# Two numerator operations moved from VectorE to GpSimd, between the two halves of each chunk's row scatters

**Profiler page.** One profiled execution on the slowest core, in us unless ns is written; L12 is line 12 of the kernel. 1 busy time (PEld: TensorE's weight loads), 2 busy tenths in 40 slices (PEclk: granted clock), 3 DMA queues, 4 the chain that ended last, 5 costly groups with the idle time before them and its releaser, 6 DMA issues.

```text
span 380.9 us, 9109 instructions
## 1 busy us (share of the span) xinstructions
PE 312.8 (82%) x2792; PEld 239.2 (63%) x2792; DVE 311.5 (82%) x979; ACT 217.0 (57%) x404; POOL 163.3 (43%) x173
## 2 busy tenths in 40 slices
PE   3656989899898998988784979999999999962940
PEld 1242674675646757466572769999899999961410
DVE  2899899999999999998898069888788888850796
ACT  1606548566485674857736237767676777740071
POOL 0000007237073370724607158777677677771000
PEclk9975899999999999999997799999999999995885
DMA  7302002031120310200101547433423331106724
GB/s 236 109 0 84 2 28 93 22 91 51 30 91 21 85 55 28 91 21 17 44 1 54 119 106 146 106 75 107 108 72 96 79 73 51 46 21 189 251 85 138
DMA packets 29545, 29.72 MB, mean 78 GB/s; under 512 B 4396, under 2 KB 25133, under 8 KB 29376
## 3 DMA queue, kind: packets, MB, share of 16 engines
q1 hardware_dynamic: 24960, 20.66, 20.2%
q0 software_dynamic: 4544, 8.54, 6.8%
HBM read 17.34 MB, written 12.75 MB: 79 GB/s over the span
## 4 chain that ended last, share of the span: by engine, by line
DVE 48%; PE 37%; issue 6%; ACT 4%; DMA 3%; DVEq 0%; POOLq 0%; SPq 0%; POOL 0%; ACTq 0%
PE ps L544 14%; PE ps L528 13%; DVE inverse L818 7%; DVE state L787 3%; DVE state L778 3%; PE ps L439 2%; DVE state L759 2%; PE ps L513 2%; PE ps L581 2%; DVE bst L874 2%; ACT x L627 2%; DVE both L810 1%; DVE aq L800 1%; DVE bst L1227 1%; DVE gated L824 1%
## 5 line engine op out<-in xcount | busy, mean ns | idle before, releaser
L1299 POOL DMA_INDIRECT routed_y<-ys,unit_id x78 | 82.1, 1052 | 29.4 <-issue 24.9
L1276 POOL DMA_INDIRECT sorted_x<-rows,slot x64 | 70.3, 1099 | 18.6 <-issue 18.6
L439 PEld LDWEIGHTS ps<-sh_raw,hid 128*128 128x128 f32 x512 | 67.0, 196 | 17.8 <-issue 7.2
L439 PE MATMUL ps<-sh_raw,hid 128*128 128x128 f32 x512 | 69.2, 282 | 5.7 <-ACT hid L648 5.7
L648 ACT ACTIVATE hid<-ps 128x512 f32<-128x512 f32 x64 | 37.4, 596 | 40.3 <-PE ps L430 40.2
L528 PE MATMUL ps<-ux,rt_w 128*128 128x256 f16 x468 | 57.5, 273 | 0.8 <-ACT ux L701 0.8
L544 PE MATMUL ps<-rt_w,hid_h 128*128 x624 | 57.0, 219 | 0.3 <-DVE hid_l L1194 0.2
L1194 DVE SCALAR_TENSOR_TENSOR hid_l<-hid,hid_h 128x512 f16<-128x512 f32 x78 | 54.3, 697 | 2.7
L544 PE MATMUL ps<-rt_w,hid_l 128*128 x312 | 54.4, 219 | 0.0
L430 PE MATMUL ps<-x1t,sh_w 128*128 128x512 f16 x192 | 52.5, 390 | 0.0
L544 PEld LDWEIGHTS ps<-rt_w,hid_h 128*128 128x128 f16 x624 | 49.6, 98 | 1.9 <-issue 0.6
(11 more groups left out here) (155 smaller groups left out, 495.5 us busy)
## 6 DMA issues: line engine op xcount, KB each, us to landing
xs<-sorted_x SPq DMA_DIRECT2D x39, 132.0 KB, 2.3
stage<-in_w_rt SPq DMA_DIRECT2D x8, 512.0 KB, 3.4
rt_w<-routed_y SPq DMA_DIRECT2D x8, 512.0 KB, 7.3
xt<-in_xT SPq DMA_DIRECT2D x8, 256.5 KB, 3.1
out<-base SPq DMA_DIRECT2D x8, 256.0 KB, 2.5
routed_y<-ys,unit_id POOLq DMA_INDIRECT x78, 2.4
sorted_x<-pad SPq DMA_DIRECT2D x9, 132.0 KB
sh_raw<-in_w_sh SPq DMA_DIRECT2D x1, 1024.0 KB, 6.3
```

The costliest lines, as they stand in the source:

```text
L439: mm = nc.tensor.matmul(Y[:, t * C:(t + 1) * C], HID[f % 4][:, t * P:(t + 1) * P], sh_raw[:, 1, f * P:(f + 1) * P], start=(f == 0 and t == ...
L1276: g_.indirect_dma_start(sorted_x, bass.IndirectOffsetOnAxis(ap=slot[c.par][:, k, t:t + 1].bitcast(U32), axis=0), rows[c.par][:, t, :], Non ...
L1299: g_.indirect_dma_start(routed_y, bass.IndirectOffsetOnAxis(ap=unit_id[:, n % MR, k:k + 1].bitcast(U32), axis=0), ys[n % YR][:, k, :], Non ...
```

**Old kernel.**

- time before, median of 3 runs: 381.07 us (380.31 to 382.09)
- the profiled execution's own time: 382.74 us
- its span in the profile: 380.9 us
- mean granted TensorE clock: 0.934 of full speed
- TensorE matmul busy: 312.8 us (82%)
- VectorE busy: 311.5 us (82%)
- ScalarE busy: 217.0 us (57%)
- GpSimd busy: 163.3 us (43%)
- chain that ended last: VectorE 48%, TensorE 37%

**Task.**

```python
def step(carry, kv_t):
    p, q, o = carry
    kt, vt = kv_t
    no = jnp.maximum(o, u + kt)
    A = jnp.exp(o - no)
    Bc = jnp.exp(u + kt - no)
    y = (A * p + Bc * vt) / (A * q + Bc)
    no2 = jnp.maximum(w + o, kt)
    A2 = jnp.exp(w + o - no2)
    B2 = jnp.exp(kt - no2)
    return ((A2 * p + B2 * vt, A2 * q + B2, no2), y)
...
x = _layernorm(x + einsum(sigmoid(r) * wkv, W_output))
top_idx = top_k(sigmoid(x @ centroids.T + routing_bias), 2)
x = _layernorm(x + x + shared_out + routed_out)
```

**Change tried.**

`numerator_a` (ap_ = expd * state) and `numerator_b` (num = ap_ + bv) leave VectorE. GpSimd computes both: the product over the whole chunk once the denominator `both` is done, and the sum in two halves, the second behind the first gating product of VectorE. VectorE waits for a half of num ahead of each gating product. The eight scatters of a chunk are split: those of the first pick stay where they were, those of the second pick are issued one step later, behind the numerators of the next chunk. The last two chunks drain at the end.

```diff
--- before.py
+++ after.py
@@ -786,15 +786,6 @@
                     dve.wait_ge(sums_carried, c.half + 1)
                 v.tensor_tensor_scan(S[:, 2, 1:CH + 1], expd[:, 1, 0, :], expd[:, 0, 0, :], S[:, 2, 0:1], ALU.mult, ALU.add).then_inc(q_done, 1)
 
-            def numerator_a(c):
-                dve.wait_ge(p_done, c.n + 1)
-                v.tensor_tensor(ap_[:, :], expd[:, 0, 1, :], state[c.par][:, 1, 0:CH], ALU.mult).then_inc(ap_done, 1)
-
-            def numerator_b(c):
-                dve.wait_ge(ap_done, c.n + 1)
-                dve.wait_ge(bv_done, c.n + 1)
-                v.tensor_tensor(num[:, :], ap_[:, :], bv[:, :], ALU.add).then_inc(num_done, 1)
-
             def old_part(c):
                 dve.wait_ge(q_done, c.n + 1)
                 v.tensor_tensor(aq[:, :], state[c.par][:, 2, 0:CH], expd[:, 0, 1, :], ALU.mult).then_inc(aq_done, 1)
@@ -816,10 +807,9 @@
                 for i in range(2):
                     half = slice(i * CH // 2, (i + 1) * CH // 2)
                     v.reciprocal(inverse[:, half], both[:, half]).then_inc(inverse_done, 1)
-                    if i == 0:
-                        dve.wait_ge(num_done, c.n + 1)
-                    elif q is not None:
+                    if i == 1 and q is not None:
                         choose_max(q)
+                    dve.wait_ge(num_done, c.n * 2 + i + 1)
                     dve.wait_ge(inverse_done, c.n * 2 + i + 1)
                     v.tensor_tensor(gated[:, half], num[:, half], inverse[:, half], ALU.mult).then_inc(gated_done, 1)
 
@@ -1006,9 +996,7 @@
                     if q is not None:
                         scan_p(c)
                     denominators(c)
-                    numerator_a(c)
                     join(c)
-                    numerator_b(c)
                     gated_out(c, q)
                 elif q is not None:
                     choose_max(q)
@@ -1257,6 +1245,19 @@
 
                 g_.tensor_tensor(waiter[:, :], zeros[:, :], zeros[:, :], ALU.add)
 
+            def numerators(c):
+
+                pool.wait_ge(p_done, c.n + 1)
+                pool.wait_ge(bv_done, c.n + 1)
+                pool.wait_ge(both_done, c.n + 1)
+                g_.tensor_tensor(ap_[:, :], expd[:, 0, 1, :], state[c.par][:, 1, 0:CH], ALU.mult).then_inc(ap_done, 1)
+                pool.wait_ge(ap_done, c.n + 1)
+                for i in range(2):
+                    half = slice(i * CH // 2, (i + 1) * CH // 2)
+                    if i == 1:
+                        pool.wait_ge(gated_done, c.n * 2 + 1)
+                    g_.tensor_tensor(num[:, half], ap_[:, half], bv[:, half], ALU.add).then_inc(num_done, 1)
+
             def row_fields(c):
 
                 field = rows[c.par][:, :, C:ROW]
@@ -1265,31 +1266,40 @@
                 g_.tensor_copy(field[:, :, 0], row_ids[:, bass.ds(c.n * TILES, TILES), 0]).then_inc(ids_done, 1)
                 g_.tensor_copy(field[:, :, 1], top_f[:, 0, :]).then_inc(ids_done, 1)
 
-            def scatter(c):
-
-                pool.wait_ge(ids_done, c.n * 2 + 2)
-                pool.wait_ge(mixrow_done, c.n * 2 + 2)
-                pool.wait_ge(slot_done, c.n + 1)
-                hold_wait()
-                for k in range(TOP_K):
-                    for t in range(TILES):
-                        g_.indirect_dma_start(sorted_x, bass.IndirectOffsetOnAxis(ap=slot[c.par][:, k, t:t + 1].bitcast(U32), axis=0),
-                                              rows[c.par][:, t, :], None).then_inc(scattered[c.par], 16)
-
-            def step(q):
-                row_fields(q)
-                scatter(q)
+            def scatter(c, k):
+
+                if k == 0:
+                    pool.wait_ge(ids_done, c.n * 2 + 2)
+                    pool.wait_ge(mixrow_done, c.n * 2 + 2)
+                    pool.wait_ge(slot_done, c.n + 1)
+                    hold_wait()
+                for t in range(TILES):
+                    g_.indirect_dma_start(sorted_x, bass.IndirectOffsetOnAxis(ap=slot[c.par][:, k, t:t + 1].bitcast(U32), axis=0),
+                                          rows[c.par][:, t, :], None).then_inc(scattered[c.par], 16)
+
+            def step(c, q, p):
+                if c is not None:
+                    numerators(c)
+                if p is not None:
+                    scatter(p, 1)
+                if q is not None:
+                    row_fields(q)
+                    scatter(q, 0)
 
             pool.wait_ge(consts_in, 48)
             g_.memset(zeros[:, :], 0).then_inc(ids_made, 1)
             pool.wait_ge(ids_made, 1)
             g_.memset(pad[:, :, 0:C], 0.0).then_inc(pad_made, 1)
             g_.memset(pad[:, :, C:ROW], float(TOKENS * TOP_K)).then_inc(pad_made, 1)
-            step(Chunk(0, 0))
-            step(Chunk(0, 1))
-            with pool.Fori(1, CHUNKS // 2) as h:
-                step(Chunk(h, 0))
-                step(Chunk(h, 1))
+            step(Chunk(0, 0), None, None)
+            step(Chunk(0, 1), Chunk(0, 0), None)
+            step(Chunk(1, 0), Chunk(0, 1), Chunk(0, 0))
+            step(Chunk(1, 1), Chunk(1, 0), Chunk(0, 1))
+            with pool.Fori(2, CHUNKS // 2) as h:
+                step(Chunk(h, 0), Chunk(h - 1, 1), Chunk(h - 1, 0))
+                step(Chunk(h, 1), Chunk(h, 0), Chunk(h - 1, 1))
+            step(None, Chunk(CHUNKS // 2 - 1, 1), Chunk(CHUNKS // 2 - 1, 0))
+            scatter(Chunk(CHUNKS // 2 - 1, 1), 1)
 
             def put_results(n):
```

**Effect.** Change in run time: -0.78%.

| | before | changed |
|---|---|---|
| time, median of 16 runs each | 381.72 us (378.49 to 383.48) | 378.62 us (376.94 to 380.26) |
| ratio, 95% interval | | 0.9922 [0.9899, 0.9945] |
| span of the profiled execution | 380.9 us | 375.2 us |
| VectorE busy | 311.5 us | 303.6 us |
| GpSimd busy | 163.3 us | 177.2 us |

The change made the kernel faster, by 3.1 us or 0.8% (the interval is 0.55% to 1.01%, which is 2.1 to 3.9 us). The forecast was 7.0 us. The two profiled executions differ by 5.7 us, more than the medians do, so the totals are taken from the medians, and the traces are used for distances inside a chunk, which repeat closely from chunk to chunk and from run to run.

A forecast was written before the change was run, and what follows sets the result against it. VectorE was taken to bound the chunk stage: 1.37 us removed less about 0.5 us of waiting gives 0.87 us a chunk, 7.0 us over eight, so 381.07 - 7.0 is 374.1 us, range 370 to 380.

The forecast's parts named there:

- VectorE bounds the chunk stage: Chunk stage: the chain of waits runs through VectorE almost without a gap, and TensorE's idle moments wait for VectorE.
- Removal worth 1.37 us a chunk: VectorE's chain in each chunk: the two numerator operations, 0.685 us each, lie on it, so moving them takes 1.37 us off.
- VectorE waits about 0.5 us for GpSimd: First gating product: GpSimd needs 2.25 us with handovers for product and half sum, VectorE's first reciprocal covers 1.745 us.
- whose half of the sum was to be hidden: Second gating product: the second half of GpSimd's sum hides behind VectorE's second reciprocal.
- The estimate of a factor of two: Product and half sum: about 1.03 us on VectorE, taken as twice as long on GpSimd, 2.05 us.
- the forecast 0.87 us: Net gain in each chunk: 1.37 us removed less 0.5 us of waiting; 7.0 us over eight chunks.
- The wait as the rival cause: Rival in the follow-ups, no chance given: the removal is worth its busy time, and waiting for GpSimd ate the difference.
- The late scatters cost nearly nothing: Moved second-pick scatters: four take about 5.0 us and land by about 152.7, before the row buffer is written at 153.91.
- the forecast had 1.2 us: Margin between the last moved scatter's landing at about 152.7 and the row buffer's write at 153.91.

**Why the prediction had the right sign and the wrong size.**

The main cause of the small gain is the size of what was taken off VectorE. The two moved operations were busy for 0.685 us each, but they held up VectorE's chain for 0.41 and 0.47 us, 0.88 us a chunk and not 1.37 us. This is shown by a kernel with no numerator on any engine and no wait for GpSimd: its chunks followed each other at 23.01 us instead of 23.78 us, 0.77 us less, where the full busy time would have given 22.4 us. Its time was 374.34 us beside 382.25 us for the kernel before. The numbers of a chunk are those of the middle of the stage; `den`, `both`, the reciprocal and the gating product follow each other on VectorE, and each reads what the one ahead of it wrote.

- **VectorE bounds the chunk stage.** Right. What left its chain came back as time: the chunks came 0.46 us closer (from 23.78 to 23.32 us), eight times that is 3.7 us, and the medians differ by 3.1 us (381.72 to 378.62; the interval is 2.1 to 3.9 us).
- **Removal worth 1.37 us a chunk (two busy times of 0.685 us).** This is the step that failed, by a factor of 1.6. Back to back, operations of 128x512 elements start 0.60 us apart though each is busy for 0.68 to 0.69 us, so each gave the chain 0.60 us at most. And each stood between a producer and its reader. With nothing between, `both` starts 0.78 us after `den` and the reciprocal 0.73 us after `both`: 0.18 and 0.13 us more than the 0.60 us of independent neighbours. 1.20 - 0.18 - 0.13 is 0.89 us, against 0.88 us in the two distances. The 0.60 us from start to start stood in the profile before the change. The chain of waits there was no price either: it gave `num` 0.60 us and `ap_` 0.06 us, and they were worth 0.47 and 0.41 us. With the product put back on VectorE alone, the distance from `den` to `both` grew by 0.41 us only. The Trainium skill ("VectorE: DVE Perf Modes", section "The DRAIN you can't avoid") says of eight VectorE copies in a row that a semaphore after each of them costs nothing extra. In this case waiting on one does cost something where the next operation needs the result of the one directly ahead: 0.13 to 0.18 us, by the starts above, and the measurement decides.
- **VectorE waits about 0.5 us for GpSimd.** Right in kind, too large in size: GpSimd took 1.086 us for the product and 0.723 us for half the sum, and from the end of `both` to the gating product 2.1 us passed. The first gating product came 0.28 us later behind its reciprocal than before, and the second one, whose half of the sum was to be hidden, another 0.07 us; over the five middle chunks the two together are 0.32 us on average. The estimate of a factor of two was high: the product took 1.59 times VectorE's 0.685 us, half the sum 1.70 times VectorE's 0.426 us for a product of that size. The Trainium skill ("GPSIMD Engine Reference", section on elementwise accounting) has a float32 addition 1.96 times as long on GpSimd at 2048 elements; the ratios measured here, at 256 and 512 elements, are lower. The two misses have opposite signs, and the first is larger: 0.49 us a chunk lost against 0.18 us won, so a part of the miss was hidden by luck. The other 0.10 us between the forecast 0.87 us and the measured 0.46 us was lost behind the second gating product: an idle moment of 0.3 us among VectorE's short operations of the norm in one chunk of five, and some short operations of the norm and the routing 0.04 to 0.08 us longer in four. What causes the idle moment isn't known.
- **The wait as the rival cause.** Ruled out. With the first gating product freed of its wait, by giving it another tile in place of the numerator, the distance fell from 23.32 to 23.26 us only, in part because that product then ran beside the end of GpSimd's sum and took 0.526 us instead of 0.426 us. The first reciprocal, which has one input, was not slowed: it took 1.753 us beside GpSimd's product, and as much in the kernel that has no numerator on any engine. The Trainium skill ("GPSIMD Engine Reference", Key points) states that GpSimd shares its SBUF interfaces with VectorE and contends with VectorE instructions that have two SBUF inputs; this case's trace agrees. That the second half of the sum waits until the first gating product is through keeps these two apart.
- **The late scatters cost nearly nothing.** Right. In one chunk of the changed kernel the last moved scatter was issued at 121.78 us and landed at 124.53 us, and the row buffer was written from 126.25 us on: a margin of 1.7 us, where the forecast had 1.2 us. With the scatters split and the numerators left on VectorE the ratio was 0.9992 [0.9965, 1.002]. With the numerators moved and the scatters not split, VectorE's wait stayed 0.31 us and the time was 377.28 us beside 382.25 us for the kernel before. The split is not what made the kernel faster; whether it costs something isn't settled, as the chunks were only 0.04 us closer without it, but the time of four runs was 1.3 us under that of the changed kernel.

Then a remainder, which is seen but not settled. TensorE's granted clock is at 1.2 GHz (0.50 of full speed) in some stretches and at 2.4 GHz in the others, and where the low one falls on matmuls that VectorE waits for, VectorE idles about a microsecond more. In the kernel before this happened near 40 us: the clock was 0.50 of full speed from 36 to 40 us (1.00 in the first profile of the changed kernel, 0.60 in the second), and VectorE idled 1.11 us in front of `logits` (not at all in the first, 0.81 us in the second). In both profiles of the changed kernel it happened near 177 us, with 1.55 us of idling where the kernel before had 0.73 us. These are the lines (in windows the granted clock is the third number from the end). A window and a piece of the timeline of the kernel before:

```profile
36.00:40.00 4.00, 4.00 (x12) 1.95 (x11) 3.60 (x5) 1.02 (x1) 0.00 (x0) 0.50 0.29 108
```

```profile
40.75 0.19 DVE L899 TENSOR_SCALAR logits<-ps 128x32 f32<-128x32 f32 x1 [1.11 <-PE ps L409]
```

Two windows of the changed kernel, then a piece of its timeline:

```profile
170.00:174.00 4.00, 2.34 (x19) 2.00 (x16) 3.79 (x19) 3.59 (x7) 2.06 (x2) 1.00 0.00 0
174.00:178.00 4.00, 3.78 (x12) 2.04 (x13) 2.15 (x4) 3.24 (x4) 2.94 (x4) 0.57 0.15 51
```

```profile
178.61 0.19 DVE L889 TENSOR_SCALAR logits<-ps 128x32 f32<-128x32 f32 x1 [1.55 <-PE ps L409]
```

In the last full distance between two chunks the changed kernel was therefore slower than before in both profiles (23.42 and 23.41 us against 22.96 us), where the four other kernels that took a numerator off VectorE had 22.3 to 22.6 us. But that loss was returned: behind the last `both` these two profiles took 191.5 and 191.8 us, the kernel before 192.9 us. So it is not why the time gained less than 3.7 us, and no cause is needed for that, since 3.7 us lies inside the measured interval of 2.1 to 3.9 us. The 5.7 us between the first two profiled executions are 0.7 us ahead of the first `both`, 1.8 us from the first to the second (where the clock near 40 us plays in), 2.3 us in the five middle distances, 0.4 us lost in the last one, and 1.4 us behind it. No run holds the clock fixed, so what the clock gives or costs in all stays open.

**What to carry to other kernels.**

Price an operation that you take off a busy engine by the distances between starts around it, not by its busy time, and ask whether it stood between a producer and its reader: here 0.685 us of busy time was worth 0.41 to 0.47 us. Price both sides of a move to a slower engine in the same way; the wait for GpSimd was under a third of a microsecond because one reciprocal covered most of its work. And try the parts of a combined change alone: the split of the scatters brought nothing (ratio 0.9992 by itself).

**What the runs showed of the hardware.**

- VectorE operations of 128x512 float32 elements start 0.60 us apart where the second doesn't read what the first wrote, while each is shown busy for 0.67 to 0.69 us. One that reads its predecessor's result starts 0.73 to 0.78 us behind it.
- GpSimd takes 1.086 us for a float32 product of two tiles of 128x512 and 0.723 us for a sum of 128x256, so the sum, at half the width, took two thirds of the product's time.
- A VectorE product with two SBUF inputs that began 0.24 us before such a GpSimd operation ended took 0.526 us instead of 0.426 us. A reciprocal took 1.753 us beside GpSimd's product, and 1.753 us in the kernel without one.
- A gating product on VectorE started 0.03 us after the end of the GpSimd sum that it waited for, and a GpSimd product 0.18 us after the end of the `both` that it waited for.
- Short VectorE operations beside an indirect scatter that GpSimd issues were longer at times: 0.20 to 0.25 us in place of 0.16 to 0.17 us, and once 0.40 us in place of 0.15 us.
